# A feed-forward's first product by Strassen's seven products over 1024 tokens, its second product added up in SBUF

**Profile.** The page is one execution under the profiler, slowest core; times in us unless marked ns, Lnnn a source line. Parts: engine busy times, 40 slices in busy tenths (PEclk is TensorE's granted clock), DMA queues, the critical chain, the costliest instruction groups (busy, mean ns, idle before and its releaser), DMA issues.

```text
span 1100.5 us, 18077 instructions
## 1 busy us (share of the span) xinstructions
PE 1070.0 (97%) x5988; PEld 856.9 (78%) x5988; DVE 520.9 (47%) x1833; ACT 389.1 (35%) x1348; POOL 332.6 (30%) x314
## 2 busy tenths in 40 slices
PE   8789999999999899999999999999999999999998
PEld 7557777776777588888888888888888888888887
DVE  6658778788787444342243243234224224224222
ACT  3678888878779401121121111111111112112111
POOL 3465664665685779220020002002002002001000
PEclk9979999999999899999999999999999999999999
DMA  9112222222442162030030020012003003002001
GB/s 332 32 28 81 76 89 69 78 85 85 127 125 70 57 220 77 1 115 1 1 115 0 0 100 15 0 30 85 0 0 114 0 0 114 0 0 77 1 1 39
DMA packets 46186, 67.05 MB, mean 61 GB/s; under 512 B 4272, under 2 KB 17072, under 8 KB 46128
## 3 DMA queue, kind: packets, MB, share of 16 engines
q1 hardware_dynamic: 45696, 66.34, 18.4%
q10 hardware_dynamic: 432, 0.01, 0.0%
HBM read 49.56 MB, written 16.78 MB: 60 GB/s over the span
## 4 chain that ended last, share of the span: by engine, by line
PE 89%; ACT 6%; DVE 3%; issue 2%; DVEq 0%; POOL 0%; ACTq 0%; POOLq 0%
PE bank L477 25%; PE bank L479 25%; PE bank L478 25%; ACT sc L719 4%; PE bank L535 3%; PE bank L544 3%; PE bank L524 3%; PE bank L503 3%; ACT pT L712 1%; DVE sc L878 1%; PE bank L561 1%; PE bank L552 1%; DVE oT_hi L808 0%; DVE wq_lo L832 0%; ACT qT L727 0%
## 5 line engine op out<-in xcount | busy, mean ns | idle before, releaser
L758 ACT ACTIVATE h_raw<-bank,b_col 128x512 f32<-128x512 f32 x128 | 88.2, 690 | 594.4 <-PE bank L479 594.4
L908 DVE CAST h_hi<-h_raw 128x512 fp32r<-128x512 f32 x128 | 64.8, 507 | 458.0 <-ACT h_raw L758 458.0
L719 ACT ACTIVATE sc<-sc,neg_max 128x128 f32<-128x128 f32 x512 | 198.7, 393 | 68.9 <-DVE neg_max L878 68.9
L477 PE MATMUL bank<-w_chunk,h_lo 128*128 128x512 f32 x512 | 200.4, 391 | 0.0
L477 PE MATMUL bank<-xT_hi,w_chunk 128*128 128x512 f32 x512 | 199.9, 390 | 0.0
L478 PE MATMUL bank<-xT_lo,w_chunk 128*128 128x512 f32 x512 | 199.6, 390 | 0.0
L479 PE MATMUL bank<-xT_hi,w_chunk 128*128 128x512 f32 x512 | 199.5, 390 | 0.0
L479 PE MATMUL bank<-w_chunk,h_hi 128*128 128x512 f32 x512 | 199.3, 389 | 0.0
L478 PE MATMUL bank<-w_chunk,h_hi 128*128 128x512 f32 x512 | 199.3, 389 | 0.0
L977 POOL TENSOR_TENSOR sc<-sc,row_inv 128x512 f32<-128x512 f32 x128 | 138.5, 1089 | 132.9 <-DVE row_inv L867 132.9
L964 POOL TENSOR_TENSOR res<-res,b_row 128x512 f32<-128x512 f32 x32 | 45.3, 1446 | 409.7 <-DMA res<-x_between 409.7
(11 more groups left out here) (61 smaller groups left out, 1265.8 us busy)
## 6 DMA issues: line engine op xcount, KB each, us to landing
xn<-in_x SPq DMA_DIRECT2D x32, 256.0 KB, 2.6
res<-in_x SPq DMA_DIRECT2D x32, 256.0 KB, 2.6
x_between<-res SPq DMA_DIRECT2D x32, 256.0 KB, 2.0
w_stage<-in_w SPq DMA_DIRECT2D x32, 256.0 KB, 3.3
xn<-x_between SPq DMA_DIRECT2D x32, 256.0 KB, 2.7
res<-x_between SPq DMA_DIRECT2D x32, 256.0 KB, 3.2
out<-res SPq DMA_DIRECT2D x32, 256.0 KB, 2.2
mask_sb<-in_mask SPq DMA_DIRECT2D x8, 256.0 KB, 3.0
```

Of the source, the lines that this page charges most:

```text
L477: pe.matmul(out_ap, a_lo, b_hi, start=start, stop=False)
L719: last = act.activation(sc[:, n, t, :], sc[:, n, t, :], ACT.Exp, bias=neg_max[:, n, t:t + 1], scale=-1.0, accum_out=row_sum[:, n, t:t + 1])
L758: act.activation(h_raw[:, m % 2, :], UP_BANK[m % 2][:, :], ACT.Relu, bias=b1_col[:, m:m + 1]).then_inc(relued, 1)
L908: dve.tensor_copy(h_hi[:, m % 2, :], h_raw[:, m % 2, :]).then_inc(hi_done, 1)
```

**Starting point.**

- median of 3 runs: 1102.44 us (1102.03 to 1104.14)
- profiled execution, its own time: 1102.26 us
- span of the profiled execution: 1100.5 us
- TensorE matmul busy: 1070.0 us (97%)
- VectorE busy: 520.9 us (47%)
- ScalarE busy: 389.1 us (35%)
- GpSimd busy: 332.6 us (30%)
- chain that ended last, by engine: PE 89%, ACT 6%, DVE 3%, issue 2%
- moved by DMA: 67.05 MB

**Task.**

```python
x = x + xattn(layernorm(x), ctx, ctx, mask, Wq, bq, Wk, bk, Wv, bv, Wo, bo)
h = relu(einsum('bsh,hi->bsi', layernorm(x), W1) + b1)      # 512 -> 2048
x = x + einsum('bsi,ih->bsh', h, W2) + b2                   # 2048 -> 512
```

**Modification.** The feed-forward now goes over four blocks of 1024 tokens, each in eight panels. A panel is two chunks of hidden features, m and m + 8. W1 of the panel (512 x 256) and the block's transposed layer norm (512 x 1024) are each seen as 2 x 2 quarters, and `up` is replaced by seven products of quarters, or of sums of quarters, of 2 x 3 matmuls each (`product`). ScalarE carries partial results from PSUM to SBUF and adds the bias (`lift`), VectorE adds further products to them (`join`), and ScalarE and VectorE split the four results into high and low. `down` makes the sum over the panel's two chunks only (2 x 3 matmuls for each of eight tiles), and VectorE adds it to the residual in SBUF (`add`). Weights are no longer held: each panel's are loaded, summed (`panel_sum`, GpSimd) and split (`panel_hi`, ScalarE; `panel_lo`, GpSimd) again in each block. The seven operands of a block are made in the last panel of the block before (`combine` on GpSimd, `operand_hi_out` on ScalarE, `operand_lo_out` on VectorE); those of the first block at the end of attention and behind it.

```diff
+PRODUCTS = ((A11, X, True), (A12, Z, True), (S2, X, False), (S1, Y, True), (S3, X, False), (A22, X, False),
+            (S4, Y, False))
+NP = len(PRODUCTS)
+C_TILES = ((0, 0), (3, 2), (1, 3), (2, 1))
+STEP = [("p", 0), ("d", 0), ("p", 1), ("d", 1), ("p", 2), ("d", 2), ("p", 3), ("d", 3), ("p", 4), ("d", 4),
+        ("p", 5), ("d", 5), ("p", 6), ("d", 6), ("d", 7)]
+STEP_0 = [("d", 0), ("d", 1), ("d", 2), ("p", 0), ("d", 3), ("p", 1), ("d", 4), ("p", 2), ("p", 3), ("d", 5),
+          ("p", 4), ("d", 6), ("p", 5), ("d", 7), ("p", 6)]
...
-            def up(n, m):
-                g = n * MC + m
-                wait(pe, relued, g - 1)
-                pe.wait_ge(w_step, 4 * m + 2)
-                for k in range(KC):
...
+            def product(n, p, q):
+                g = n * PANELS + p
+                of, to, opens = PRODUCTS[q]
+                if p == 0:
+                    pe.wait_ge(operand_ready, n * NP + q + 1)
+                if q == 0:
+                    pe.wait_ge(a_ready, g * 3 + 1)
+                    wait(pe, lifted, g * 4)
+                elif q == 1:
+                    wait(pe, joined, g * 3 - 2)
+                elif q == 2:
+                    pe.wait_ge(a_ready, g * 3 + 3)
+                    pe.wait_ge(lifted, g * 4 + 1)
+                elif q == 3:
+                    wait(pe, joined, g * 3)
+                elif q == 4:
+                    pe.wait_ge(lifted, g * 4 + 2)
+                elif q == 5:
+                    pe.wait_ge(lifted, g * 4 + 3)
+                else:
+                    pe.wait_ge(joined, g * 3 + 2)
+                for k in range(HALF_K):
+                    last = three(UP_BANK[to][:, :], a_hi[p % 2][:, of, k, :], a_lo[p % 2][:, of, k, :],
+                                 op_hi[q][:, k, :], op_lo[q][:, k, :], opens and k == 0, k == HALF_K - 1, to != Z)
+                last.then_inc(product_done, 1)
+            def down(n, p, t):
+                g = n * PANELS + p
+                if t == 0:
+                    pe.wait_ge(h_ready, g * 4 + 3)
+                    pe.wait_ge(w2_ready, g + 1)
+                elif t == TILES:
+                    pe.wait_ge(h_ready, g * 4 + 4)
+                wait(pe, added, g * (2 * TILES) + (t - 3))
+                tok = slice(t % TILES * P, (t % TILES + 1) * P)
+                for m in range(2):
+                    c = t // TILES * 2 + m
+                    last = three(ACC_BANK[t % 4][:, :], h_hi[p % 2][:, c, tok], h_lo[p % 2][:, c, tok],
+                                 w2_hi[p % 2][:, m, :], w2_lo[p % 2][:, m, :], m == 0, m == 1)
+                last.then_inc(down_done, 1)
...
+            def lift(n, p, k):                                          # ScalarE
+                g = n * PANELS + p
+                act.wait_ge(product_done, g * NP + (1, 3, 5, 6)[k])
+                wait(act, h_ready, g * 4 + (-3, 0, -2, -1)[k])
+                m = p + (PANELS if k >= 2 else 0)
+                act.activation(part[k][:], UP_BANK[X][:, :], ACT.Relu if k == 3 else ACT.Identity,
+                               bias=b1_col[:, m:m + 1]).then_inc(lifted, 1)
...
+                    lift(n, p, 0)                                       # ScalarE's order in a panel
+                    if window:
+                        operand_hi_out(n + 1, 0)
...
+                    next_panel(n, p, 1, last)
+                    lift(n, p, 1)
...
+                    next_panel(n, p, 2, last)
...
+                    lift(n, p, 2)
+                    h_hi_out(n, p, 1)
...
+                    lift(n, p, 3)
+                    h_hi_out(n, p, 2)
...
+            def join(n, p, k):                                          # VectorE
+                g = n * PANELS + p
+                to, held, products, lifts = ((Z, 0, 2, 1), (Y, 2, 5, 3), (Y, 1, 7, 3))[k]
+                dve.wait_ge(product_done, g * NP + products)
+                dve.wait_ge(lifted, g * 4 + lifts)
+                dve.tensor_tensor(part[held][:], UP_BANK[to][:, :], part[held][:], ALU.add).then_inc(joined, 1)
...
+            def add(n, p, t):                                           # VectorE
...
+                dve.tensor_tensor(res_of(t), ACC_BANK[t % 4][:, :], res_of(t), ALU.add).then_inc(added, 1)
...
+            def panel_sum(n, p, k):                                     # GpSimd
...
+                dst, left, right, op = ((1, A21_, A22_, ALU.add), (2, A11_, A21_, ALU.subtract),
+                                        (0, s_raw[:, 1], A11_, ALU.subtract),
+                                        (3, A12_, s_raw[:, 0], ALU.subtract))[k]
+                pool.tensor_tensor(s_raw[:, dst], left, right, op).then_inc(s_made, 1)
...
+            def combine(n, k):                                          # GpSimd
...
+                dst, left, right = ((B12, B12, B11), (t2[:], B22, B12), (B11, t2[:], B11), (B21, B21, t2[:]))[k]
+                pool.tensor_tensor(dst, left, right, ALU.subtract).then_inc(turned_raw, 1)
...
+            product(0, 0, 0)                                            # TensorE behind the last attention block
+            x_turn_2(0, 1, 1)
+            turn(end, 2)
+            product(0, 0, 1)
+            x_turn_2(0, 1, 2)
...
+            last_o(0)
+            last_o(1)
+            product(0, 0, 2)
+            last_o(2)
+            product(0, 0, 3)
+            product(0, 0, 4)
+            last_o(3)
+            product(0, 0, 5)
+            product(0, 0, 6)
```

More of the change, by code:

```diff
@@ L53 @@
 MC = INTER // P
+PANELS = MC // 2
+FB = NB // 2
+HALF_K = KC // 2
 WARM_UP = 52
@@ L409, in attention @@
                     sp.wait_ge(v_ready, B)
-                    for m in range(STAGE):
-                        load_chunk(m)
+                    load_a(0)
+                    load_w2(0)
+                if blk.last:
+                    sp.wait_ge(a_ready, 3)
+                    load_a(1)
                 def reload(t):
@@ L447, in _ @@
[L447 to L470, removed]
+            for t in range(TILES):
+                sp.wait_ge(o_out, (NB - 1) * TILES + t + 1)
+                sp.dma_start(x2_v[B - 1, PAIRS - 1, t], res[:, t, :]).then_inc(stored[t], 16)
+            def load_x(n, group, t):
+                sp.wait_ge(x_done, n * (2 * TILES) + x_index(group - 1, t) + 1)
+                sp.dma_start(xn[:, t, :], x2_f[n + 1, group % 2, t]).then_inc(in_x[t], 16)
@@ new lines, in weights, with feed_forward @@
+            def weights(n, p, last):
+                g = n * PANELS + p
+                if not (last and p + 2 >= PANELS):
+                    sp.wait_ge(a_ready, (g + 2) * 3)
+                    load_a((p + 2) % PANELS)
+                if not (last and p + 1 >= PANELS):
+                    sp.wait_ge(w2_ready, g + 1)
+                    load_w2((p + 1) % PANELS)
+            def feed_forward(n, first=False, last=False):
+                for p in range(PANELS):
+                    if p == 0 and not last:
+                        for t in range(TILES):
+                            load_x(n, 2, t)
+                    if p == 4 and not last:
+                        for t in range(TILES):
+                            load_x(n, 3, t)
+                    if p == 0 and not first:
+                        for t in range(2 * TILES + 2):
+                            if t < 2 * TILES:
+                                store(n, t)
+                            if t >= 2:
+                                load_res(n, t - 2)
+                            if t == 4:
+                                weights(n, p, last)
+                    elif p == 0:
+                        for t in range(2 * TILES):
+                            load_res(n, t)
+                        weights(n, p, last)
+                    else:
+                        weights(n, p, last)
@@ L473, in _, with three @@
+            feed_forward(0, first=True)
+            with sp.Fori(1, FB - 1) as n:
+                feed_forward(n)
+            feed_forward(FB - 1, last=True)
+            for t in range(2 * TILES):
+                store(FB, t)
+            for t in range(2 * TILES):
+                sp.wait_ge(stored[t], 16 * (FB + (NB if t < TILES else 0)))
         @block.tensor
         def _(pe):
[L475 to L479, removed]
+            def three(out_ap, a_hi, a_lo, b_hi, b_lo, start, stop, goes_on=False):
+                pe.matmul(out_ap, a_lo, b_hi, start=start, stop=False, skip_group_check=goes_on)
+                pe.matmul(out_ap, a_hi, b_lo, start=False, stop=False, skip_group_check=goes_on)
+                return pe.matmul(out_ap, a_hi, b_hi, start=False, stop=stop, skip_group_check=goes_on)
@@ L634, in down @@
[L634 to L643, removed]
@@ new lines, in x_turn_2, with feed_forward @@
+            def x_turn_2(n, group, t):
+                pe.wait_ge(x_out, n * (2 * TILES) + x_index(group, t))
+                x_turn(TURN_BANK, t, n * (2 * TILES) + (x_index(group, t) + 1))
+            def feed_forward(n, first=False, last=False):
```

(190 more changed lines are left out.)

438 lines of the change are left out of this document (285 added, 153 removed).

**Forecast.** The prediction took TensorE alone to bound the feed-forward: 1059 us after saving 192 matmuls, plus 3 us for boundaries, 6 for the transition and 1 for the tail, made 1069 us, range 1057 to 1085, chance of faster 0.88.

**Effect.** The kernel now needs 1.6% less time.

| | before | after |
|---|---|---|
| median, us | 1102.34 (1102.03 to 1104.14, 4 runs) | 1084.41 (1079.48 to 1087.80, 4 runs) |
| ratio, 95% interval | | 0.9835 (0.9815 to 0.9854) |
| profiled execution, its own time, us | 1102.26 | 1082.75 |
| span of the profiled execution, us | 1100.5 | 1081.0 |
| matmuls | 5988 | 5796 |

The kernel became faster by 1.65%, 18 us. The four times after spread over 8 us, and follow the mean granted clock of each run: 1079.48 us at 0.994, 1082.75 at 0.986, 1086.07 at 0.981, 1087.80 at 0.980. The waits in the traces carry the verdicts, beside pairs of runs at a like clock.

The account below looks back on a forecast made before the run.

Parts of the forecast that it names:

- The rest of the change: Everything beyond the saved matmuls: 1 us on each of three block boundaries, 6 us at the transition, 1 us for the tail.
- The gain: Feed-forward: 3072 matmuls become 2880; the 192 that go, at a 0.227 us pitch, are worth 43.6 us, giving 1059 us.
- VectorE, ScalarE and GpSimd fit into an ordinary panel: Within a panel's 20.4 us of matmuls, VectorE needs 12 us, ScalarE about 9 and GpSimd 12.9, so all fit.
- The feared handover: Lift between two products, 1.36 us of matmuls: losing 1.5 us in each of 32 panels gives 1117 us; slower overall 0.09.
- The boundaries: Block's last panel: six double-width operand splits (9 to 14 us more) fill VectorE; next panel gives room; 1 us each.
- The transition: Attention to feed-forward: combinations and next panel's splits queue on GpSimd, some 26 us against about 20 of matmuls; 6 us added.
- The tail: End of the kernel: 1 us added.

**Why the prediction was right in direction and about half in size.**

**Main cause.** The kernel went from 1102.3 to 1084.4 us because TensorE alone sets the time of the feed-forward and 192 of its 5988 matmuls went. With that many put back, by making one product of each panel twice, the changed kernel took 1126.9 us: the 192 are worth 42.5 us. The rest of the change costs about 24 us. The prediction put 10 us for it, and that is why the gain is 18 us and not 33. Some 17 of the 24 us are added waits of TensorE at the transition from attention and at the three boundaries between blocks, where the operands of the products are made; the other 7 us stood in no term of the prediction and were not isolated.

The median of 1084.4 us lies 0.6 us under the upper end of the range, 1085, and two of the four runs lie above it: that the range held owes something to luck.

**The gain, predicted as 43.6 us from a pitch of 0.227 us: right.** The product made twice measured 42.5 us, and between boundaries the trace after has TensorE busy for 83.00 us of 83.

**VectorE, ScalarE and GpSimd fit into an ordinary panel: right.** In 83 us, some four panels, VectorE is busy for 47.5, ScalarE for 36.7 and GpSimd for 52.4 us: 11.7, 9.0 and 12.9 us a panel, where 12, 9 and 12.9 had been put. No wait of TensorE lies inside an ordinary panel behind the second. The feared handover, ScalarE's copy out of PSUM (a lift) between the fifth and the sixth product with 1.36 us of matmuls to hide it, cost nothing there.

**The boundaries, put at 1 us on each of three: mis-sized.** Waits there come to 7.2 us, 5.9 of them for VectorE; the other 1.3 us stand where TensorE's loop over the middle blocks starts over. The step added up VectorE's work at an average crowded rate and found room in the next panel. The sum itself was about right (9 to 14 us for six operand splits; the seven of a boundary took 12.9 us), the room was not. In these traces VectorE's operations with two SBUF inputs don't run beside a GpSimd operation that reads SBUF; the later one stands until the other has ended. A subtraction cut to 16 elements per partition still took 2.05 us and ended with a GpSimd operation of 2.40 us. With single splits stretched to as much as 3.10 us (1.22 alone), VectorE's join, the addition that TensorE's seventh product needs, comes 1.8 us late at each boundary. Cutting GpSimd's combinations at the boundaries to 8 columns, with VectorE's work unchanged, took TensorE's waits for VectorE away and gave 1078.9 us; cutting VectorE's splits instead took them away too and gave 1073.7 us, at a higher clock. So the splits alone would have fitted; the splits held up by GpSimd did not.

The Trainium skill, on its page "SBUF — State Buffer", section "Who interferes with whom", states that VectorE and GpSimd share a pair of SBUF ports under a lock held for a whole instruction, and that a VectorE instruction with two SBUF inputs contends with a GpSimd instruction that reads SBUF. The trace agrees: the 16-element subtraction ended at 550.29 us, GpSimd's operation at 550.26. The same section of the Trainium skill says that a VectorE instruction with at most one SBUF input, outside the two-port modes, doesn't contend; the trace agrees here too, as the adds that read PSUM and SBUF held 0.69 us throughout.

**The transition, put at 6 us: mis-sized, and its reason incomplete.** Waits there rose from 4.7 to 14.7 us, 10 us more: from 4.7 to 6.5 in attention's last units, and 5.8 and 2.4 us new in the first and the second panel. The prediction saw GpSimd's queue (26 us of work against 20 us of matmuls; the trace has 29.5 us of it), and that was right: with its combinations and last biases in the first block cut to 8 columns, the four waits of the first panel, 5.8 us, went. It did not see that VectorE's splits would be held by the same queue (6.1 us for two), nor that the second panel's weights would stand in line behind twelve 256 KB loads: W2 landed at 421.5 us, and TensorE waited 2.4 us for what ScalarE makes behind it. Moving the W2 load ahead of the residual's alone didn't help: ScalarE then waited for W1, still behind the residual, and TensorE 4.7 us for ScalarE. With W1 moved ahead as well, in the kernel that also has all the other work cut, VectorE waited for the residual, and TensorE 3.0 us. When GpSimd was relieved without touching the loads, TensorE's wait for the weights grew to 5.5 us and the kernel gained only 4.6 us.

**The tail, put at 1 us: nothing.** From the start of the last matmul to the end of the span it is 3.7 us in both profiles (from 1096.81 us before, from 1077.33 after).

**What stays open.** With the combinations, the operand splits of blocks two to four and the last biases cut, and the weight loads moved, the kernel took 1071.9 us, 13 us above the 1059 us that the saved matmuls alone would have given. Its trace has 3.0 us of waiting at the second panel and 3.5 us at the place where TensorE's loop starts over, and behind the latter a granted clock of 0.83 over 20 us. The rest of the 13 us was not taken apart. The clock is one candidate (0.83 over 360 to 400 us too, beside 0.91 in the kernel before), but no run held it fixed.

**What to carry to other kernels.**

In a kernel where TensorE is busy for all of a stage, a matmul saved is worth its pitch, and Strassen's seven products for eight paid 42.5 us here; look for the price where the operands are made, not inside the steady panels. Don't add up VectorE's and GpSimd's work as if they ran side by side: list which operations of VectorE read two SBUF tiles, and put those with GpSimd's durations into one line. And when weights are streamed, look at which loads stand ahead of them in the queue at the first use.

**What the runs showed of the hardware that was not expected.**

- An operation of VectorE can take ten times as long as it does alone: 128 x 16 elements took 0.17 us alone and 2.05 us with a GpSimd operation before it.
- TensorE stood where its loop over the two middle blocks begins the second turn, at the second boundary: 1.2 to 1.4 us in the changed kernel, with the operand splits cut, with the W2 load moved and with GpSimd relieved at the transition; 3.0 us without combinations at the boundaries, 3.5 us with everything cut and 4.0 us with a product made twice (there two matmuls later). The profile names no releaser, or an add of VectorE; that this add is the cause is unlikely, as with GpSimd relieved TensorE went on at 730.40 us, just before the same add ended (730.43). At the first and the third boundary, where no turn starts over, TensorE stands there for at most 0.3 us, for a low part, and the loop of the kernel before, with six turns and a shorter body, shows no such wait. The Trainium skill, "Runtime: NRT & Kernel Launch", section "Instruction fetch mechanics", says that a taken branch to a target outside the instructions held makes the engine fetch them first. The runs fit this, as packets of the instruction queues lie around these places, but no run isolated it.
- The granted clock of the changed kernel differed more from run to run (0.980 to 0.994) than that of the kernel before in the 14 runs beside the edited kernels (0.987 to 0.995), and 8 us of time went with it. In both profiles the clock fell where TensorE had idled at the end of attention, to 0.83 after and 0.91 before over 360 to 400 us.
